# Second attention written out group by group, with one projection issued earlier

**Profile.** One profiled execution on the slowest core, in us unless ns is written; L12 is line 12 of the kernel. 1 busy time (PEld: TensorE's weight loads), 2 busy tenths in 40 slices (PEclk: granted clock), 3 DMA queues, 4 the chain that ended last, 5 costly groups with the idle time before them and its releaser, 6 DMA issues.

```text
span 1434.2 us, 28666 instructions
## 1 busy us (share of the span) xinstructions
PE 1281.4 (89%) x8102; PEld 1088.2 (76%) x8102; DVE 1045.0 (73%) x2575; ACT 864.5 (60%) x2157; POOL 868.8 (61%) x780
## 2 busy tenths in 40 slices
PE   6999999989979995989999999899989998988992
PEld 4888999989878883767777777677777778877882
DVE  5777666648678557568888888788878887678655
ACT  2455555556437552468887787677778875426652
POOL 4665666533445773566868686778777750345772
PEclk9999999999979997989999999999999999979997
DMA  4111111003336345012222222222221202336335
GB/s 133 33 33 33 33 32 32 24 11 87 127 113 204 104 130 198 16 45 65 53 65 51 64 52 64 53 56 60 56 60 45 59 1 80 111 103 202 120 104 191
DMA packets 53457, 111.28 MB, mean 78 GB/s; under 512 B 11248, under 2 KB 23488, under 8 KB 53056
## 3 DMA queue, kind: packets, MB, share of 16 engines
q1 hardware_dynamic: 42176, 82.76, 20.1%
q0 software_dynamic: 9024, 24.65, 5.7%
q10 hardware_dynamic: 2112, 2.10, 0.4%
HBM read 66.74 MB, written 15.47 MB: 57 GB/s over the span
## 4 chain that ended last, share of the span: by engine, by line
PE 30%; issue 15%; POOL 15%; DVE 7%; DMA 6%; ACT 2%; SPq 1%; POOLq 0%; DVEq 0%; ACTq 0%
PE ps L1613 17%; PE ps L1777 7%; POOL pb_odd L1211 4%; DMA raw_w<-in_wx 3%; POOL yt L1211 3%; PE ps L2016 2%; POOL z L1211 2%; PE ps L1891 2%; POOL rb L1196 2%; POOL pb_low L1211 2%; PE ps L1858 1%; DVE pt_lo L947 1%; DVE x_res L888 1%; POOL ra L1200 1%; DMA rope<-in_rope_b 1%
## 5 line engine op out<-in xcount | busy, mean ns | idle before, releaser
L947 DVE TENSOR_TENSOR pt_lo<-ps,pt_hi 128x512 fp32r<-128x512 f32 (+3 forms) x384 | 205.1, 547 | 54.6 <-ACT pt_hi L1531 48.1
L932 DVE TENSOR_REDUCE nmb<-ps 128x1 f32<-128x1024 f32 (+7 forms) x256 | 191.6, 749 | 30.9 <-PE ps L1613 29.8
L1531 ACT CAST pt_hi<-ps 128x512 fp32r<-128x512 f32 (+3 forms) x384 | 178.5, 480 | 58.7 <-PE ps L2016 52.6
L1613 PE MATMUL ps<-kh,qh 128*128 128x512 f32 (+3 forms) x768 | 198.9, 368 | 5.9 <-issue 3.3
L1613 PE MATMUL ps<-pt_hi,vst 128*128 128x512 f32 (+3 forms) x384 | 156.7, 408 | 1.6 <-DVE ra L912 1.6
L1613 PEld LDWEIGHTS ps<-kh,qh 128*128 128x128 f32 x768 | 129.1, 191 | 28.7 <-ACT yt L1521 5.1
L1148 POOL DMA_INDIRECT z<-zbuf,gidx x94 | 95.2, 1013 | 73.6 <-DVE sidx L778 30.3
L1613 PE MATMUL ps<-pt_lo,vst 128*128 128x512 f32 (+3 forms) x384 | 133.0, 350 | 0.0
L1309 ACT ACTIVATE pa<-sma,nmax 128x192 f32<-128x192 f32 x128 | 57.3, 449 | 119.6 <-DVE nmax L596 119.6
L1211 POOL TENSOR_TENSOR pb_odd<-pb_odd,rib 128x1024 f32<-128x1024 f32 (+1 forms) x64 | 105.3, 1670 | 24.2 <-DVE rib L939 23.6
L1100 POOL TENSOR_TENSOR pa<-pa,rinv 128x384 f32<-128x384 f32 x64 | 52.9, 827 | 108.8 <-DVE rinv L604 108.7
(11 more groups left out here) (252 smaller groups left out, 4161.6 us busy)
## 6 DMA issues: line engine op xcount, KB each, us to landing
raw_w<-in_wx SPq DMA_DIRECT2D x36, 608.0 KB, 4.1
rb<-raw SPq DMA_DIRECT2D x176, 64.0 KB, 2.0
yg<-ybuf SPq DMA_DIRECT2D x8, 1024.0 KB, 8.1
qh<-qt_hi SPq DMA_DIRECT2D x60, 128.0 KB, 2.3
qh<-qt_lo SPq DMA_DIRECT2D x60, 128.0 KB, 2.3
wa<-in_wa SPq DMA_DIRECT2D x16, 384.0 KB, 3.2
wb<-in_wb SPq DMA_DIRECT2D x8, 384.0 KB, 3.2
lb<-in_lb SPq DMA_DIRECT2D x16, 168.0 KB, 2.4
```

What stands on the lines that cost most here:

```text
L932: v.tensor_reduce(nmb[:, par, i:i + 1], ps[:, b:b + 2, :].rearrange("p b k -> p (b k)")[:, 0:P * (t + 1)], AX.X, ALU.max, negate=True).the ...
L947: v.tensor_tensor(pt_lo[:, s % 3, at], ps[:, 4 + s % 2, at], pt_hi[:, s % 3, at].bitcast(F32), ALU.subtract).then_inc(sem("b_pt_lo"), 1)
L1531: s_.copy(pt_hi[:, s % 3, at], ps[:, 4 + s % 2, at]).then_inc(sem("b_pt_hi"), 1)
L1613: return t_.matmul(o, l, r, start=start, stop=stop)
```

**Old kernel.**

- time, median of 3 runs: 1441.16 us (1438.91 to 1445.41)
- profiled execution, its time / its span: 1436.03 us / 1434.2 us
- TensorE (PE) busy: 1281.4 us, 89% of the span
- VectorE (DVE) busy: 1045.0 us, 73%
- ScalarE (ACT) / GpSimd (POOL) busy: 864.5 us, 60% / 868.8 us, 61%

**Reference program.**

```python
def _L0_attn_b_ref(x, Wq, Wk, Wv, Wo):
    H, KVH, D = (32, 8, 64)
    g = H // KVH
    q = (x @ Wq).reshape(b, s, H, D).transpose(0, 2, 1, 3)
    k = (x @ Wk).reshape(b, s, KVH, D).transpose(0, 2, 1, 3)
    v = (x @ Wv).reshape(b, s, KVH, D).transpose(0, 2, 1, 3)
    pos = jnp.arange(s)
    q = apply_rope(q, pos)
    k = apply_rope(k, pos)
    k = jnp.repeat(k, g, axis=1)
    v = jnp.repeat(v, g, axis=1)
    scores = jnp.einsum('bhqd,bhkd->bhqk', q, k) / jnp.sqrt(jnp.float32(D))
    scores = jnp.where(causal[None, None], scores, jnp.finfo(x.dtype).min)
    attn = jax.nn.softmax(scores, axis=-1)
    out = jnp.einsum('bhqk,bhkd->bhqd', attn, v)
    return out.transpose(0, 2, 1, 3).reshape(b, s, H * D) @ Wo
```

**Change tried.** All eight groups are written out on every engine, so the counts waited for in groups 2 to 5 become constants and no engine branches back. In the table, the fourth projection of a group (`proj` 3) moves from 20628 to 19300. On TensorE it stood at 628 in the third head, behind the last slot of products (9075), a turn (9105), the first score tile of the head after next (9353) and one more turn (9631) of the second head. At 9300 it comes right behind the turn at 9105. It waits for the same counts as it did, among them `b_ot` for both halves of the group's second head. It happens in groups 0 to 6.

```diff
         def all_groups(engine, group):
 
-            group(0, 0)
-            group(1, 1)
-            with engine.Fori(1, NG // 2 - 1) as i:
-                for gp in range(2):
-                    group(2 * i + gp, gp)
-            group(NG - 2, 0)
-            group(NG - 1, 1)
+            for g in range(NG):
+                group(g, g % 2)
...
     "o_add": [13528, 13726],
-    "proj": [2962, 5984, 12664, 20628, 30385, 32448],
+    "proj": [2962, 5984, 12664, 19300, 30385, 32448],
     "raw": [3565, 5512, 12941, 18784, 29512, 32525],
```

**Outcome.** New time over old: 1.0039, so close to no change.

The changed kernel takes 1444.28 us (median of 14 runs, 1442.49 to 1448.05), the kernel before beside it 1439.23 us (14 runs). The ratio is 1.0039, 95% interval 1.0026 to 1.0052: by the ratio 5.6 us slower. The profiled execution spans 1441.3 us against 1434.2 us.

What follows compares the result with a forecast made beforehand. TensorE was taken to set the pace in the second attention, busy 91 to 95% of most windows. From 1441 us, minus 6.5 for writing out the groups, plus 9 for the moved projection, gave 1444 us, range 1432 to 1456.

Steps and rivals of the forecast that it cites:

- a gain of 6.5: Second attention, groups written out: turn back and loop exit saved, 5 to 8 us, taken as 6.5 us; nothing from constants.
- a cost of 9 us: Moved fourth projection: 1.7 us of standing in each of seven groups, 12 us, less a quarter.
- The gain from the loop's turn back: TensorE, second attention: 3.27 us issue stop plus some microseconds at 0.63 instead of 0.39 us per product; about 5 us.
- The part of the gain put on the loop's exit: Around the loop's exit: granted clock 0.91 for 20 us, 1.8 us of lost work that may go too.
- The stop at the moved projection: TensorE waits for bank 7 to be freed: about 2.1 us less 0.4 us of small waits, in seven groups, 12 us.
- The score tile comes out 3.7 us later, but its exponentials are still in time: Score tile now issued behind the moved projection: 3.7 us later, with its exponentials claimed still in time.
- a quarter off for engines that catch up: Other engines catch up during TensorE's stops, so part of its later waits shrinks: 12 us of cost becomes 9 us.
- The slower side: Each 2 us stop lowers the clock for about 4 us, 1.5 us more in seven groups: 1455 us; slower given 0.36.
- The faster side: TensorE's later waits absorb the whole stop at the moved projection: 1435 us or less; faster given 0.27.

**Why the prediction was right, and where its terms were off.**

**Main cause.** The change is slower by 0.39% because issuing the fourth projection ahead of the score tile costs more than writing out the groups saves. With the groups written out and nothing moved the kernel took 1430.5 us, ratio 0.9943 to the kernel before: 8.2 us saved. The full change has the ratio 1.0039, so the move costs 0.96%, 13.8 us, in the written-out kernel; with the loop kept and the projection moved the kernel took 1455.04 us, ratio 1.0125. Most of the 13.8 us hangs on the order of VectorE behind TensorE's stop: with VectorE taking the maximum of the late score tile behind four other operations, and TensorE's stops as long as before, 11.2 us of it were gone (1433.3 us, ratio 0.9961).

**The forecast of 1444 us, close to no change, by a gain of 6.5 and a cost of 9 us.** The time measured was 1444.28 us. Both terms were too small, 6.5 for 8.2 and 9 for 13.8, and the errors partly cancelled. The two signs were right; that the sum came out within 1 us is luck.

**The gain from the loop's turn back, put at about 5 us for TensorE's stop and the lower clock behind it.** Right in kind, too small. TensorE stood 3.27 us for issue, and its granted clock was 0.50, the lower of the two levels (1.2 GHz), from 912 to 914 us. Left out was VectorE's own turn back: it stood 2.22 us for issue up to 899.40 us, TensorE waited 2.04 us for the low part behind it, and the clock was 0.50 from 902 to 904 us too. With two loops of a single turn, which keep the registers but never branch back, no engine stood for issue as long as 0.5 us, the granted clock from 900 to 920 us was 1.00 instead of 0.83, and the kernel took 1431.37 us (ratio 0.9957, 6.2 us saved). TensorE's two stops sum to 5.3 us. How much of the rest is the clock stays open, as it fell in other places in the written-out kernel: the mean of the whole profiled execution is 0.959 with the groups written out and 0.960 before. The Trainium skill, "Advanced Engine Details and Errata", section "Control Flow Timing", gives a compare-and-branch about 108 ns; the measured stop is some thirty times that, so the branch instruction isn't what cost here. Between 907 and 911 us of the kernel before the trace shows four packets on the two instruction queues; that the stop is a wait for instructions to be loaded fits this, but no run tested it.

**The part of the gain put on the loop's exit, 1.8 us.** Not borne out. The granted clock of 0.91 that was put down to the exit comes, in the kernel before, with a 1.35 us wait of TensorE for the cosine product of a projection. A window of 0.91 is there in the changed kernel as well, at 840 to 860 us, where no loop ends; it comes with the same wait, of 1.32 us.

**The stop at the moved projection, 2.1 us less 0.4 us of small waits, in seven groups.** Right in kind and near in size. The projection needs the PSUM bank that the output just finished still fills; TensorE now waits 1.48 us for the addition on VectorE that frees it, seven times, 10.4 us in all. The same wait made by VectorE's order alone, with the groups written out and TensorE's order as before, cost 8.5 us (ratio 1.0002 against 0.9943).

**"The score tile comes out 3.7 us later, but its exponentials are still in time", and a quarter off for engines that catch up.** This step was wrong. VectorE takes its operations in order, and the maximum of the late tile stood ahead of others whose inputs were ready: VectorE stood still for 2.76 us where it had run without a gap. What came behind was late, and TensorE's waits for the low parts of the turned blocks of probabilities rose from 19.9 us, with nothing moved, to 26.4 us. The later waits did not shrink, they grew. With this maximum put behind four other operations, and TensorE's 10.4 us of stops as they were, the time fell to 1433.3 us (ratio 0.9961), 11.2 us less. The same order of VectorE with the projection at its old place gained nothing beyond the intervals (0.995 against 0.9943), so most of the 11.2 us are those of the late tile. The Trainium skill, "PSUM — Partial Sum Buffer", section "Engine vs sequencer instructions", says that the queues of ScalarE, VectorE and GpSimd are strictly first in, first out; the 2.76 us agree.

**Why the costs of 8.5 and 11.2 us don't add up to 19.7 but to 13.8 us.** They were not measured on the same kernel and share part of the delay. What a stop of TensorE costs hangs on the order of VectorE behind it: 11.1 us of stops cost 8.5 us in the one kernel, and 10.4 us of stops, with the late maximum taken behind the ready operations, only 2.6 us (ratio 0.9961 against 0.9943), which is not clear of the intervals. That the earlier projection also gives time back is not shown. It takes away ScalarE's seven waits for the rotation of the piece that it makes, 12.6 us in the written-out kernel with nothing moved; but VectorE's other order, with nothing moved, took them away as well, 0.3 us being left, and the kernel was no faster (0.995). Nor was it with ScalarE's rounding of this piece put later: that took 5.8 us off TensorE's waits for low parts, but brought 5.5 us of new waits for exponentials (0.9956 against 0.9943).

**The slower side: each stop lowers the clock, 1455 us.** Not seen in the changed kernel: no fall of the granted clock follows any of the seven stops of 1.48 us. The window that holds one of them, from 720 to 740 us, has 1.00, the higher of the two levels, 2.4 GHz. With the loop kept and the projection moved, it fell behind one of the seven, of 2.00 us (0.60 and 0.55 from 804 to 808 us). The length of a stop alone does not tell: the wait of 1.32 us above was followed by the lower clock, those of 1.48 us were not.

**The faster side: the later waits absorb the stop, 1435 us or less.** It doesn't happen by itself. With the bank freed one place earlier and the late tile's maximum later the time was 1430.29 us, ratio 0.9946, the same as with the projection at its old place, with 6.5 us of stops left; what makes up for these is not shown.

**What to carry to other kernels.**

When an operation is moved forward in an in-order engine, look at what it pushes back: here the tile behind it fed another engine in order, and that engine stood with ready work behind the late input. Move the consumer's order along with the producer's, and time two independent edits apart, since a saving of 8 us hid a loss of 14. A loop whose body is long can cost microseconds at its turn back, on each engine at its own time: look for idle time put down to issue on every engine, and for what waits behind it (here 2.22 us on VectorE, then 3.27 us on TensorE ten microseconds later).

**What I had not expected of the hardware.**

Writing the groups out did not bring more packets on the instruction queues: over the second attention the two queues carried 73 packets with the loop and 58 without (29 and 44, against 26 and 32). Stops of TensorE of about 0.5 us in each group did not show in the time (ratio 0.9932 with them, 0.9943 without, intervals of 0.2%), while stops of 1.6 us cost 8.5 us over seven groups, 1.2 us each.
